# Redistributing the rotary stage of the second attention over VectorE, GpSimd and ScalarE

## The chip, the cores and the metric

The kernel runs on one core of a Trainium2 chip. A core has five engines with queues of their own: TensorE (PE, with its weight loads as PEld), VectorE (DVE), ScalarE (ACT), GpSimd (POOL) and SyncE (SP), which here issues nearly all DMAs. The metric is the device time of one execution in microseconds; a time given as a median is over several executions.

## The reference

Eight sequences of 512 tokens of width 256 pass seven stages: a routed feed-forward network, an attention with 8 heads, the routed network again, a feed-forward network with four-bit rounding (fp4), an attention with 16 query heads over 4 key/value heads of size 64, and the fp4 network again. The change is in the second attention. Cut to what matters:

```python
x = layernorm(x)
q = (x @ Wq).reshape(B, L, 16, 64);  k = (x @ Wk).reshape(B, L, 4, 64);  v = (x @ Wv).reshape(B, L, 4, 64)
# cos, sin [L, 64], both halves equal; rotate_half(t) = concat([-t2, t1])
q = q * cos + rotate_half(q) * sin
k = k * cos + rotate_half(k) * sin
attn = softmax(einsum(q, k) * 64 ** -0.5)          # 4 query heads share a key head
out = einsum(attn, v).reshape(B, L, 1024) @ Wo     # added to x
```

With t1 and t2 the halves of a head, the rotation is low = t1 * cos - t2 * sin and high = t2 * cos + t1 * sin.

## The kernel before

Everything is written by hand: each stage is five functions, one for each engine, with semaphores between them; an engine carries out its instructions in the order of its function. Between stages all engines meet at a barrier. The activations x stay in SBUF throughout.

TensorE multiplies float32 in three passes. Each operand is split into a rounded part hi (type fp32r) and a remainder lo = value - hi, also rounded, and `matmul3` (L140 to L144) adds hi x hi, hi x lo and lo x hi. So every operand needs a copy that rounds and a subtraction.

**The rotation stage** (class Qkv1, about 1974 to 2268 us of the profile) goes over 8 batches. In each, VectorE normalises 512 tokens (`ln_moments` L110, with a power on GpSimd at L138, then `ln_normalise` L124), TensorE transposes them (L1785), ACT and VectorE split them (`xT_hi` L1668, `xT_lo` L1721), and TensorE forms 5 groups of 128 x 512 pairs: group 0 holds the keys, groups 1 to 4 the queries. A group n has two PSUM banks, a with the lower halves of its heads and b with the upper ones, and slot n % 2. Then the values (L1816 to L1818) follow. For each group:

- VectorE multiplies b by sin (L1727) and a by cos (L1730), both read from PSUM.
- ACT copies a (L1676) and b (L1678) to SBUF.
- GpSimd multiplies these by sin (L1639) and cos (L1642), and makes the sums low (L1645) and high (L1648).
- ACT rounds low and high (L1684, L1686), VectorE makes their remainders (L1736, L1739), and SP stores all four planes to the DRAM tensor qk_d (L1623).

The tables of cos and sin exist twice, for queries with the factor 1/8 and for keys without it. TensorE takes group n when VectorE and ACT have read group n - 2.

**The attention stage** (class Attn1, from 2268 to about 3160 us) goes through steps g, four for each of 128 heads: TensorE forms scores (L2015), VectorE their maximum (L1958), ACT the exponential (L1929), GpSimd divides by the row sum (L1908, from L1968's reciprocal), TensorE transposes (L2023) from nine steps later on, ACT and VectorE split (L1935, L1962), TensorE multiplies by v (L2038). The output matrix Wo is loaded in it after the first four heads' queries (L1880), split by ACT after step 6 (L1918, L1919) and by VectorE after step 8 (L1982), and used at once by `project_out` (L1998, L2000).

`ln_moments` also copies the means of `ln_stats` into `ln_mean` (L117), which nothing reads. All stages use it.

Of the kernel before, what the change touches and what calls it, by code (L numbers as in the profile page):

```python
# [14 lines left out]
F32 = mybir.dt.float32  # L15
# [68 lines left out]
def macaron(nc, emb, l0, ffn0, l1, ffn1, tables, out):  # L84
    with ExitStack() as ctx:
# [9 lines left out]
        ln_mean = sb("ln_mean", [P, TT], F32)  # L95
        ln_var = sb("ln_var", [P, TT], F32)
# [13 lines left out]
        def ln_moments(dve, S, b, batch=None):  # L110
# [5 lines left out]

            nc.vector.tensor_copy(ln_mean[:, :], ln_stats[:, :, 1])  # L117
# [1462 lines left out]
        class Qkv1:  # L1580
            R = Layout(rounded, 0, R_ELEMS)
            F = Layout(plain, 0, F_ELEMS)
            w_hi, w_lo = R.take(KD, WQKV), R.take(KD, WQKV)
# [4 lines left out]
            cos, sin = F.take(2, SEQ), F.take(2, SEQ)  # L1588
# [5 lines left out]
            ab_ps = psum[:, 2:6, :]  # L1594
            v_ps = psum[:, 6:8, :].rearrange("p a (t d) -> p (a t) d", d=D)
            SEMS = ("raw tables w_hi w_lo " + LN_SEMS + " xT_ps xT_hi xT_lo ab_ps ab_sb turned crossed low high"
                    " hi lo v_ps v_hi v_lo st0 st1 vst0 vst1")

        NGRP1 = 1 + H1 // 4
        QK1 = (KV1 + H1) * D1  # L1600

# [11 lines left out]
        def qkv1_sync(sp, S):  # L1613
            A = Qkv1
            wq, wk, wv, _ = l1
# [4 lines left out]
            for n in range(NGRP1 * NBATCH):  # L1620
                b, c = divmod(n, NGRP1)
                sp.wait_ge(S["lo"], 2 * (n + 1))
# [6 lines left out]
            for i in range(2):  # L1629
                sp.wait_ge(S[f"st{i}"], 16 * NGRP1 * NBATCH // 2)  # L1630
                sp.wait_ge(S[f"vst{i}"], 16 * NBATCH // 2)

        def qkv1_gpsimd(pool, S):
            A = Qkv1

            def turn(n):
                which, at = (1 if n % NGRP1 == 0 else 0), n % 2
                pool.wait_ge(S["ab_sb"], 2 * n + 1)
                nc.gpsimd.tensor_tensor(A.a_sb[:, at], A.a_sb[:, at], A.sin[:, which], ALU.mult  # L1639
                                        ).then_inc(S["crossed"], 1)  # L1640
                pool.wait_ge(S["ab_sb"], 2 * n + 2)
                nc.gpsimd.tensor_tensor(A.b_sb[:, at], A.b_sb[:, at], A.cos[:, which], ALU.mult  # L1642
                                        ).then_inc(S["crossed"], 1)
                pool.wait_ge(S["turned"], 2 * (n + 1))
                nc.gpsimd.tensor_tensor(A.low[:, at], A.low[:, at], A.high_sin[:, at], ALU.subtract  # L1645
                                        ).then_inc(S["low"], 1)
                pool.wait_ge(S["crossed"], 2 * (n + 1))
                nc.gpsimd.tensor_tensor(A.b_sb[:, at], A.b_sb[:, at], A.a_sb[:, at], ALU.add).then_inc(S["high"], 1)  # L1648

            ln_gpsimd(pool, S, 0)  # L1650
            pool.wait_ge(S["tables"], 2 * 16)
            for b in range(NBATCH):
                for c in range(NGRP1):
                    if c == 1 and b + 1 < NBATCH:
                        ln_gpsimd(pool, S, b + 1)
                    turn(NGRP1 * b + c)

        def qkv1_scalar(act, S):
            A = Qkv1
            act.wait_ge(S["raw"], 3 * 16)  # L1660
            for hi, raw in halves_first(A.w_hi):
                nc.scalar.activation(hi, raw, ACT.Copy).then_inc(S["w_hi"], 1)
# [7 lines left out]
            def copy_out(n):  # L1670
                at = n % 2
                act.wait_ge(S["ab_ps"], n + 1)
                act.wait_ge(S["lo"], max(2 * (n - 1), 0))
                if n < 2:
                    act.wait_ge(S["w_lo"], 3)
                nc.scalar.activation(A.a_sb[:, at], A.ab_ps[:, 2 * at], ACT.Copy).then_inc(S["ab_sb"], 1)  # L1676
                act.wait_ge(S["turned"], 2 * n + 1)
                nc.scalar.activation(A.b_sb[:, at], A.ab_ps[:, 2 * at + 1], ACT.Copy).then_inc(S["ab_sb"], 1)  # L1678

            def hi(n):  # L1680
                at = n % 2
                act.wait_ge(S[f"st{at}"], 16 * (n // 2))
                act.wait_ge(S["low"], n + 1)
                nc.scalar.activation(A.out[:, at, 0], A.low[:, at], ACT.Copy).then_inc(S["hi"], 1)  # L1684
                act.wait_ge(S["high"], n + 1)
                nc.scalar.activation(A.out[:, at, 1], A.b_sb[:, at], ACT.Copy).then_inc(S["hi"], 1)  # L1686
# [9 lines left out]

            xT_hi(0)
            for b in range(NBATCH):
                for c in range(NGRP1):
                    n = NGRP1 * b + c  # L1700
                    copy_out(n)
                    if n:
                        hi(n - 1)
                    if c == 2 and b + 1 < NBATCH:
                        xT_hi(b + 1)
                v_hi(b)
            hi(NGRP1 * NBATCH - 1)

        def qkv1_vector(dve, S):
            A = Qkv1  # L1710

            def xn_free(eng, b):
                eng.wait_ge(S["xT_ps"], max(b - 1, 0))

            def normalise(b):
                ln_normalise(dve, S, b, A.xn[:, b % 2], xn_free)
# [42 lines left out]
            for b in range(NBATCH):  # L1759
                for c in range(NGRP1):  # L1760
                    n = NGRP1 * b + c
                    turn(n)
                    if c == 0 and b:
                        v_lo(b - 1)
                    if n:
                        lo(n - 1)
# [380 lines left out]
```

## Time and profile before

| | us |
|---|---|
| median of 3 executions (lowest, highest) | 3510.67 (3501.77, 3512.93) |
| the profiled execution's own time | 3505.2 |
| its span | 3503.5 |
| PE busy | 2958.1 (84%) |
| VectorE busy | 2512.9 (72%) |
| ACT busy | 1920.7 (55%) |
| GpSimd busy | 1473.3 (42%) |

Times in the trace are counted from the start of the span. Shares are over the whole program with its seven stages; the change touches mainly two of them, so stretches of these are read apart. In a row of waits the engine named first waited for the instruction behind the arrow; in a row of a timeline the square brackets give the idle time before it and its releaser. L numbers are lines of the kernel before.

### The profile page before, as it was taken

What the parts mean: (1) busy time and instruction counts of PE and PEld (TensorE: products, weight loads), DVE (VectorE), ACT (ScalarE), POOL (GpSimd) and SP (SyncE); (2) the same over time, 40 slices, a digit from 0 to 9 for tenths busy, and PEclk for the clock granted to TensorE, in tenths of its full rate; (3) what the DMA queues carried; (4) which work ended last, traced back from release to release, by engine and by line L of the source; (5) the groups of instructions that cost most, each with busy time, mean ns of one, the idle gap of its engine ahead of it and who ended that gap; (6) DMA issues with size and microseconds to landing.
All of it is one profiled execution on the core that took longest, in us unless ns stands there. A gap on an engine that the chain in (4) does not pass through costs nothing. (4 is left out here: it accounts for less than half of the span.)

```text
span 3503.5 us, 52805 instructions
## 1 busy us (share of the span) xinstructions
PE 2958.1 (84%) x17660; PEld 2500.9 (71%) x17660; DVE 2512.9 (72%) x4676; ACT 1920.7 (55%) x4017; POOL 1473.3 (42%) x1367
## 2 busy tenths in 40 slices
PE   7999968888888799994777766479999999996786
PEld 6889856666666688983777645357777777775776
DVE  6433467777777653347898788668888888887986
ACT  4444446666667444442333333368888888872332
POOL 3200422222221130032444498756676666663443
PEclk9999979999999899996898887789999999998898
DMA  5557300000000124641100144542222222201001
GB/s 170 203 188 266 112 19 1 0 0 0 0 0 1 64 84 171 219 148 47 46 0 0 55 189 178 204 104 71 69 68 73 67 73 66 74 22 50 0 0 48
DMA packets 120381, 276.06 MB, mean 79 GB/s; under 512 B 20086, under 2 KB 55926, under 8 KB 113270
## 3 DMA queue, kind: packets, MB, share of 16 engines
q1 hardware_dynamic: 108662, 178.27, 15.7%
q0 software_dynamic: 11520, 95.24, 7.4%
q8 instruction: 112, 1.84, 0.2%
q14 instruction: 87, 0.71, 0.1%
HBM read 182.87 MB, written 90.58 MB: 78 GB/s over the span
## 5 line engine op out<-in xcount | busy, mean ns | idle before, releaser
L142 PE MATMUL psum<-rounded 128*128 128x512 f32 (+3 forms) x1856 | 680.3, 367 | 49.5 <-DVE rounded L550 9.4
L143 PE MATMUL psum<-rounded 128*128 128x512 f32 (+3 forms) x1856 | 657.7, 354 | 0.0
L144 PE MATMUL psum<-rounded 128*128 128x512 f32 (+3 forms) x1856 | 656.3, 354 | 0.0
L1908 POOL TENSOR_TENSOR plain<-plain 128x512 f32<-128x512 f32 x512 | 520.9, 1049 | 263.8 <-DVE plain L1968 263.8
L556 DVE TENSOR_TENSOR rounded<-plain,rounded 128x512 fp32r<-128x512 f32 x272 | 187.6, 690 | 379.7 <-ACT rounded L373 373.3
L1958 DVE TENSOR_REDUCE plain<-psum 128x1 f32<-128x512 f32 x512 | 351.1, 686 | 145.0 <-PE psum L2015 132.3
L1929 ACT ACTIVATE plain<-psum,plain 128x512 f32<-128x512 f32 x512 | 353.8, 691 | 168.1 <-DVE plain L1958 167.8
L142 PEld LDWEIGHTS psum<-rounded 128*128 128x128 f32 (+1 forms) x1856 | 376.4, 203 | 89.4 <-issue 40.4
L144 PEld LDWEIGHTS psum<-rounded 128*128 128x128 f32 (+1 forms) x1856 | 373.1, 201 | 34.5
L143 PEld LDWEIGHTS psum<-rounded 128*128 128x128 f32 (+1 forms) x1856 | 375.1, 202 | 24.1
L2015 PE MATMUL psum<-rounded 128*128 128x512 f32 x1024 | 323.1, 398 | 47.2 <-DMA rounded<-qk_d 27.2
L1962 DVE TENSOR_TENSOR rounded<-psum,rounded 128x512 fp32r<-128x512 f32 x512 | 347.2, 678 | 7.0 <-ACT rounded L1935 6.4
L2023 PEld LDWEIGHTS psum<-ident,plain 128*128 128x128 f32 x2048 | 226.2, 141 | 136.6 <-issue 84.1
L2038 PE MATMUL psum<-rounded 128*128 128x512 f32 x1024 | 321.8, 395 | 0.5 <-DVE rounded L1962 0.5
L2023 PE MATMUL psum<-ident,plain 128*128 128x128 f32 x2048 | 316.2, 277 | 5.9 <-DVE rounded L1962 4.6
L694 PE MATMUL psum<-rounded 128*128 128x256 f32 x1088 | 310.7, 286 | 9.5 <-DVE x L570 8.7
L1935 ACT ACTIVATE rounded<-psum 128x512 fp32r<-128x512 f32 x512 | 304.2, 594 | 8.1 <-PE psum L2038 7.2
L696 PE MATMUL psum<-rounded 128*128 128x256 f32 x1088 | 307.2, 282 | 0.0
L695 PE MATMUL psum<-rounded 128*128 128x256 f32 x1088 | 306.8, 282 | 0.0
L138 POOL TENSOR_TENSOR ln_rstd<-ln_var,half_neg 128x4 f32<-128x4 f32 x52 | 56.9, 1095 | 582.3 <-DVE ln_var L122 582.3
L2015 PEld LDWEIGHTS psum<-rounded 128*128 128x128 f32 x1024 | 194.5, 191 | 96.1 <-issue 44.1
L1357 POOL TENSOR_TENSOR plain<-plain 128x704 f32<-128x704 f32 x64 | 121.5, 1899 | 311.5 <-ACT plain L1303 311.5
(193 smaller groups left out, 6775.0 us busy)
## 6 DMA issues: line engine op xcount, KB each, us to landing
qk_d<-rounded SPq DMA_DIRECT2D x40, 1024.0 KB, 4.2
rounded<-qk_d SPq DMA_DIRECT2D x512, 64.0 KB, 2.0
rounded<-qk_d SPq DMA_DIRECT2D x128, 128.0 KB, 2.7
y_sorted<-plain SPq DMA_DIRECT2D x19, 512.0 KB, 3.9
plain<-x_sorted SPq DMA_DIRECT2D x18, 512.0 KB, 11.1
v_d<-rounded SPq DMA_DIRECT2D x8, 1024.0 KB, 6.2
rounded<-v_d SPq DMA_DIRECT2D x32, 256.0 KB, 3.3
plain<-in_L_ffn_w_dram SPq DMA_DIRECT2D x4, 1024.0 KB, 6.7
```

The costliest lines, as they stand in the source:

```text
L142: nc.tensor.matmul(out_, w_hi, v_hi, start=start, stop=False)
L143: nc.tensor.matmul(out_, w_hi, v_lo, start=False, stop=False)
L144: return nc.tensor.matmul(out_, w_lo, v_hi, start=False, stop=stop)
L694: nc.tensor.matmul(out_, hi, w2_hi[:, s, :], start=start, stop=False, skip_group_check=True)
L696: last = nc.tensor.matmul(out_, lo, w2_hi[:, s, :], start=False, stop=stop, skip_group_check=True)
L1908: nc.gpsimd.tensor_tensor(pr, pr, A.r_sum[:, at:at + 1].to_broadcast([P, SEQ]), ALU.mult).then_inc(S["norm"], 1)
L1929: nc.scalar.activation(A.prob[:, h % 3, i, :], A.s_ps[:, e % 2, :], ACT.Exp, bias=A.neg_max[:, at:at + 1], accum_out=A.row_sum[:, at:at + ...
L1958: nc.vector.tensor_reduce(A.neg_max[:, at:at + 1], A.s_ps[:, g % 2, :], AX.X, ALU.max, negate=True).then_inc(S["neg_max"], 1)
L1962: nc.vector.tensor_tensor(A.pT_lo[:, t % 2, :], A.pT_ps[:, t % 2, :], A.pT_hi[:, t % 2, :].bitcast(F32), ALU.subtract).then_inc(S["pT_lo"], 1)
L2015: last = nc.tensor.matmul(A.s_ps[:, g % 2, :], A.q[:, n % A.NQ, i * P:(i + 1) * P], A.k[:, n // 4 % A.NK, part, :], start=part == 0, stop= ...
L2023: last = nc.tensor.transpose(A.pT_ps[:, t % 2, j * P:(j + 1) * P], A.prob[:, n % 3, j, i * P:(i + 1) * P], ident[:, :])
L2038: last = nc.tensor.matmul(A.o_ps[:, n % 2, :], A.v[:, n // 4 % A.NK, i, :], part[:, a % 2, :], start=i == 0 and m == 0, stop=i == QT1 - 1 ...
```

## The change

- `turn(n)` on VectorE makes two products of both banks at once: `by_cos` (a and b by cos) and `by_sin` (a and b by sin), each 128 x 1024 out of PSUM into SBUF. It waits for `lo` of group n - 2. The two copies of ACT out of PSUM and the two products of GpSimd are gone.
- GpSimd makes the two sums of every group in place in `by_cos`, and after them the remainder of the group before (128 x 1024 into the rounded output). `on_vector(n)` is False for every n, so the branches for sums on VectorE are not used.
- ACT rounds both sums in one operation of 1024 elements. It also normalises x, by `ln_rstd` and `ln_shift` = -mean * rstd, which VectorE forms.
- The factor 1/8 moves from the tables into Wq: ACT scales the raw query weights ahead of `w_hi`. The tables have one plane each.
- Wo is loaded at the start of the rotation stage and split in it: by ACT at n = 7 and by VectorE at n = 8. The attention stage finds `wo1` and `wo2` in place.
- `ln_mean` is copied only where the batch is a loop register.

```diff
+            if not isinstance(b, int):
+                nc.vector.tensor_copy(ln_mean[:, :], ln_stats[:, :, 1])
...
         class Qkv1:
+            wo1, wo2 = R.take(H1, D), R.take(H1, D)
...
-            low, high_sin = F.take(2, SEQ), F.take(2, SEQ)
-            a_sb, b_sb = F.take(2, SEQ), F.take(2, SEQ)
+            by_cos, by_sin = F.take(2, 2, SEQ), F.take(2, 2, SEQ)
+            raw_o = F.take(H1, D)
...
+        def on_vector(n):
+            return False
+        def sums_before(n):
+            return 2 * sum(on_vector(m) == on_vector(n) for m in range(n + 1))
...
         def qkv1_sync(sp, S):
             sp.dma_start(A.sin, tables[3]).then_inc(S["tables"], 16)
+            for half in range(2):
+                sp.dma_start(A.raw_o[D1 * half:D1 * (half + 1)],
+                             wo.rearrange("(h p) n -> p h n", p=D1)).then_inc(S["raw_o"], 16)
...
         def qkv1_gpsimd(pool, S):
             ln_gpsimd(pool, S, 0)
+            for n in range(NG + 1):
+                at = n % 2
+                if n % NGRP1 == 1 and n // NGRP1 + 1 < NBATCH:
+                    ln_gpsimd(pool, S, n // NGRP1 + 1)
+                if n < NG and not on_vector(n):
+                    pool.wait_ge(S["by_sin"], n + 1)
+                    nc.gpsimd.tensor_tensor(A.by_cos[:, at, 0], A.by_cos[:, at, 0], A.by_sin[:, at, 1], ALU.subtract
+                                            ).then_inc(S["sum"], 1)
+                    nc.gpsimd.tensor_tensor(A.by_cos[:, at, 1], A.by_cos[:, at, 1], A.by_sin[:, at, 0], ALU.add
+                                            ).then_inc(S["sum"], 1)
+                if n:
+                    at = (n - 1) % 2
+                    pool.wait_ge(S["hi"], n)
+                    nc.gpsimd.tensor_tensor(A.out[:, at, 2:4], A.by_cos[:, at], A.out[:, at, 0:2].bitcast(F32),
+                                            ALU.subtract).then_inc(S["lo"], 1)
 
         def qkv1_scalar(act, S):
+            def normalise(b):
+                act.wait_ge(S["ln_shift"], b + 1)
+                act.wait_ge(S["xT_ps"], max(b - 1, 0))
+                for t in range(TT):
+                    last = nc.scalar.activation(A.xn[:, b % 2, t, :], x[:, b * TT + t, :], ACT.Identity,
+                                                bias=ln_shift[:, t:t + 1], scale=ln_rstd[:, t:t + 1])
+                last.then_inc(S["xn"], 1)
...
             def hi(n):
                 at = n % 2
                 act.wait_ge(S[f"st{at}"], 16 * (n // 2))
+                act.wait_ge(S["summed" if on_vector(n) else "sum"], sums_before(n))
+                nc.scalar.activation(A.out[:, at, 0:2], A.by_cos[:, at], ACT.Copy).then_inc(S["hi"], 1)
...
+            normalise(0)
+            act.wait_ge(S["raw"], 3 * 16)
+            nc.scalar.activation(A.raw[:, :, D:QK1], A.raw[:, :, D:QK1], ACT.Copy, scale=scale).then_inc(S["scaled"], 1)
+            act.wait_ge(S["scaled"], 1)
+            for hi_, raw in halves_first(A.w_hi):
+                nc.scalar.activation(hi_, raw, ACT.Copy).then_inc(S["w_hi"], 1)
             xT_hi(0)
+            for n in range(NG + 1):
+                b, c = divmod(n, NGRP1)
+                if n:
+                    hi(n - 1)
+                if c == 1 and b + 1 < NBATCH:
+                    normalise(b + 1)
+                if c == 3 and b + 1 < NBATCH:
+                    xT_hi(b + 1)
+                if c == 0 and b:
+                    v_hi(b - 1)
+                if n == 7:
+                    act.wait_ge(S["raw_o"], 2 * 16)
+                    nc.scalar.activation(A.wo1, A.raw_o, ACT.Copy).then_inc(S["wo1"], 1)
+                    nc.scalar.activation(A.wo2[0:D1], A.raw_o[0:D1], ACT.Copy).then_inc(S["wo2"], 1)
 
         def qkv1_vector(dve, S):
+            def shift(b):
+                dve.wait_ge(S["ln_rstd"], b + 1)
+                dve.wait_ge(S["xn"], b)
+                nc.vector.scalar_tensor_tensor(ln_shift[:, :], ln_mv[:, :, 0], -1.0, ln_rstd[:, :], ALU.mult, ALU.mult
+                                               ).then_inc(S["ln_shift"], 1)
...
             def turn(n):
+                at = n % 2
                 dve.wait_ge(S["ab_ps"], n + 1)
+                dve.wait_ge(S["lo"], max(n - 1, 0))
+                cos, sin = (w.unsqueeze(1).to_broadcast([P, 2, SEQ]) for w in (A.cos, A.sin))
+                nc.vector.tensor_tensor(A.by_cos[:, at], A.ab_ps[:, at], cos, ALU.mult).then_inc(S["by_cos"], 1)
+                if not on_vector(n):
+                    nc.vector.tensor_tensor(A.by_sin[:, at], A.ab_ps[:, at], sin, ALU.mult).then_inc(S["by_sin"], 1)
+                    return
...
+            for n in range(NG):
+                b, c = divmod(n, NGRP1)
+                turn(n)
+                if c == 2 and b:
+                    v_lo(b - 1)
+                if b + 1 < NBATCH:
+                    if c == 0:
+                        moments(b + 1)
+                    if c == 1:
+                        shift(b + 1)
+                    if c == 3:
+                        xT_lo(b + 1)
+                if n == 8:
+                    dve.wait_ge(S["wo1"], 1)
+                    nc.vector.tensor_tensor(A.wo2[D1:], A.raw_o[D1:], A.wo1[D1:].bitcast(F32),
+                                            ALU.subtract).then_inc(S["wo2"], 1)
             v_lo(NBATCH - 1)
-            lo(NGRP1 * NBATCH - 1)
 
         def qkv1_tensor(pe, S):
             def group(n):
                 if n >= 2:
-                    pe.wait_ge(S["turned"], 2 * (n - 1))
-                    pe.wait_ge(S["ab_sb"], 2 * (n - 1))
+                    if on_vector(n - 2):
+                        pe.wait_ge(S["summed"], sums_before(n - 2))
+                    else:
+                        pe.wait_ge(S["by_sin"], n - 1)
```

## Rows read from the trace of the kernel before

**Rows 1.** The stores of the stage by line: count, ns min/median/max, first and last start in us.

```profile
L1623 SPq DMA_DIRECT2D qk_d<-rounded x40: 359/360/377, 2000.3 to 2260.3; - x40
```

**Rows 2.** Window of the rotation stage: busy us of each engine, granted clock, DMA share.

```profile
2034.00:2066.00 32.00, 20.91 (x92) 17.09 (x92) 28.24 (x37) 11.78 (x22) 28.25 (x20) 0.82 0.44 166
```

**Rows 3.** Longest wait from 2030 to 2258 us: total us, times, longest.

```profile
PE psum L1785 <- DVE plain L128: 77.9, 6, 13.0
```

**Rows 4.** Durations by line in the rotation stage: ns min/median/max.

```profile
L1727 DVE TENSOR_TENSOR plain<-psum,plain x40: 673/678/692, 1991.6 to 2249.5; 128x512 f32<-128x512 f32 x40
...
L1739 DVE TENSOR_TENSOR rounded<-plain,rounded x40: 693/1759/1789, 1998.5 to 2259.6; 128x512 fp32r<-128x512 f32 x40
...
L1645 POOL TENSOR_TENSOR plain<-plain x40: 1257/1726/1755, 1994.8 to 2256.4; 128x512 f32<-128x512 f32 x40
```

**Rows 5.** Window of the attention stage, columns as in rows 2.

```profile
2400.00:2600.00 200.00, 198.74 (x1200) 158.22 (x1199) 173.89 (x304) 163.22 (x390) 139.02 (x151) 1.00 0.25 69
```

**Rows 6.** Timeline of the rotation stage's end: start us, us, engine, line.

```profile
2256.45 1.26 POOL L1645 TENSOR_TENSOR plain<-plain 128x512 f32<-128x512 f32 x1
2257.67 1.26 POOL L1648 TENSOR_TENSOR plain<-plain 128x512 f32<-128x512 f32 x1
...
2259.62 0.69 DVE L1739 TENSOR_TENSOR rounded<-plain,rounded 128x512 fp32r<-128x512 f32 x1
```

**Rows 7.** Durations by line of other sizes and inputs, columns as in rows 4.

```profile
L1357 POOL TENSOR_TENSOR plain<-plain x64: 1702/1724/2375, 1672.2 to 3472.7; 128x704 f32<-128x704 f32 x64
...
L1908 POOL TENSOR_TENSOR plain<-plain x512: 1033/1041/5272, 2282.1 to 3149.3; 128x512 f32<-128x512 f32 x171
...
L1755 DVE TENSOR_TENSOR rounded<-plain,rounded x3: 685/1486/1492, 1981.5 to 1984.4; 128x1280 fp32r<-128x1280 f32 x2, 128x512 fp32r<-128x512 f32 x1
```

**Rows 8.** Timeline of the rotation stage's start, several engines.

```profile
1980.25 2.95 ACT L1662 ACTIVATE rounded<-plain 128x1280 fp32r<-128x1280 f32 x3 [11.84 <-DMA plain<-in_L_attn_Wv_dram]
...
1986.39 0.77 PE L142 MATMUL psum<-rounded 128*128 128x512 f32 x1 [5.74 <-DVE rounded L1721]
...
1991.10 0.40 PE L144 MATMUL psum<-rounded 128*128 128x512 f32 x1
...
1991.63 0.69 DVE L1727 TENSOR_TENSOR plain<-psum,plain 128x512 f32<-128x512 f32 x1 [5.39 <-PE psum L144]
1992.24 0.68 DVE L1730 TENSOR_TENSOR plain<-psum,plain 128x512 f32<-128x512 f32 x1
```

**Rows 9.** Timeline, the handovers of the first layer norm.

```profile
1975.96 0.17 DVE L122 TENSOR_SCALAR ln_var<-ln_mv 128x4 f32<-128x4 f32 x1
1976.21 1.01 POOL L138 TENSOR_TENSOR ln_rstd<-ln_var,half_neg 128x4 f32<-128x4 f32 x1 [10.18 <-DVE ln_var L122]
1977.25 1.38 DVE L128 TENSOR_SCALAR plain<-x,ln_mv,ln_rstd 128x256 f32<-128x256 f32 x4 [1.12 <-POOL ln_rstd L138]
```

**Rows 10.** Timeline of the attention stage's fill, several engines.

```profile
2282.07 4.03 POOL L1908 TENSOR_TENSOR plain<-plain 128x512 f32<-128x512 f32 x4 [23.14 <-DVE plain L1968]
...
2283.38 0.19 ACT L1929 ACTIVATION_READ_ACCUMULATOR plain<-psum,plain 128x1 f32 x1
2291.39 3.62 ACT L1918 ACTIVATE rounded<-plain 128x4096 fp32r<-128x4096 f32 x1 [7.82 <-DMA plain<-in_L_attn_Wo_dram]
...
2298.42 0.67 ACT L1929 ACTIVATE plain<-psum,plain 128x512 f32<-128x512 f32 x1
...
2301.36 4.42 DVE L1982 TENSOR_TENSOR rounded<-plain,rounded 64x4096 fp32r<-64x4096 f32 x1
...
2301.40 8.27 POOL L1908 TENSOR_TENSOR plain<-plain 128x512 f32<-128x512 f32 x4 [15.30 <-DVE plain L1968]
...
2306.53 0.69 ACT L1929 ACTIVATE plain<-psum,plain 128x512 f32<-128x512 f32 x1 [4.48 <-DVE plain L1958]
...
2307.69 0.69 ACT L1929 ACTIVATE plain<-psum,plain 128x512 f32<-128x512 f32 x1
```

**Rows 11.** The copy of the means, by line, columns as in rows 4.

```profile
L117 DVE COPY ln_mean<-ln_stats x52: 169/170/1026, 6.5 to 3415.7; 128x4 f32<-128x4 f32 x52
```

More of the change, by code:

```diff
@@ L1587, in macaron @@
             xn = F.take(2, TT, D)
-            cos, sin = F.take(2, SEQ), F.take(2, SEQ)
+            cos, sin = F.take(SEQ), F.take(SEQ)
             at = F.at
-            low, high_sin = F.take(2, SEQ), F.take(2, SEQ)
-            a_sb, b_sb = F.take(2, SEQ), F.take(2, SEQ)
+            by_cos, by_sin = F.take(2, 2, SEQ), F.take(2, 2, SEQ)
+            raw_o = F.take(H1, D)
             raw = arena_view(plain, at, KD, WQKV)
             xT_ps = psum[:, 0:2, :]
-            ab_ps = psum[:, 2:6, :]
+            ab_ps = psum[:, 2:6, :].rearrange("p (s a) n -> p s a n", a=2)
             v_ps = psum[:, 6:8, :].rearrange("p a (t d) -> p (a t) d", d=D)
-            SEMS = ("raw tables w_hi w_lo " + LN_SEMS + " xT_ps xT_hi xT_lo ab_ps ab_sb turned crossed low high"
-                    " hi lo v_ps v_hi v_lo st0 st1 vst0 vst1")
+            SEMS = ("raw scaled raw_o tables w_hi w_lo wo1 wo2 " + LN_SEMS + " ln_shift xT_ps xT_hi xT_lo ab_ps by_cos by_sin"
+                    " sum summed hi lo v_ps v_hi v_lo st0 st1 vst0 vst1")
         NGRP1 = 1 + H1 // 4
         QK1 = (KV1 + H1) * D1
+        NG = NGRP1 * NBATCH
+        def on_vector(n):
+            return False
+        def sums_before(n):
+            return 2 * sum(on_vector(m) == on_vector(n) for m in range(n + 1))
         def halves_first(w):
@@ L1709, in qkv1_vector, with moments @@
         def qkv1_vector(dve, S):
             A = Qkv1
[L1712 to L1716, printed above, removed]
+            def moments(b):
+                for t in range(TT):
+                    last = nc.vector.bn_stats(ln_stats[:, t, :], x[:, b * TT + t, :])
+                last.then_inc(S["ln_stat"], 1)
+                dve.wait_ge(S["ln_stat"], b + 1)
+                for t in range(TT):
+                    last = nc.vector.bn_aggr(ln_mv[:, t, :], ln_stats[:, t, :])
+                last.then_inc(S["ln_mv"], 1)
+                dve.wait_ge(S["ln_mv"], b + 1)
+                nc.vector.tensor_scalar(ln_var[:, :], ln_mv[:, :, 1], EPS, None, ALU.add).then_inc(S["ln_var"], 1)
@@ L1758, in qkv1_vector @@
             dve.wait_ge(S["w_lo"], 3)
[L1759 to L1766, printed above, removed]
-                    if b + 1 < NBATCH:
-                        if c == 0:
-                            ln_moments(dve, S, b + 1)
-                        if c == 1:
-                            normalise(b + 1)
-                        if c == 3:
-                            xT_lo(b + 1)
+            for n in range(NG):
+                b, c = divmod(n, NGRP1)
[13 more added lines that the diff above has]
+                                            ALU.subtract).then_inc(S["wo2"], 1)
             v_lo(NBATCH - 1)
-            lo(NGRP1 * NBATCH - 1)
         def qkv1_tensor(pe, S):
```

112 lines of the change are left out of this document (19 added, 93 removed).

## The prediction

> **What bounds the kernel now.** I read the page's engine shares first, then the stage by its stores and in windows, its waits, its groups of instructions, and last single instructions in order of time, there and where the next stage fills. The stage forms 40 groups (8 batches by 5) of rotated queries or keys. The stores of qk_d start at 2000.3 and 2260.3 us [rows 1]: 260.0 / 39 = 6.67 us a group. In a window PE is busy 21 of 32 us, VectorE 28, GpSimd 28, ACT 12 [rows 2]. So VectorE and GpSimd bind it together; the largest waits are PE's for VectorE's normalise, 77.9 us in six [rows 3]. They slow each other: L1739 takes 0.69 us at best and 1.76 in the median, L1645 1.26 and 1.73 [rows 4]; the products that read PSUM stay at 0.68 [rows 4]. GpSimd has four operations a group, and its 28.25 us in a window of 32 / 6.67 = 4.8 groups make 5.9 each [rows 2]. The attention stage behind it is bound by PE at full clock, 198.7 of 200 us [rows 5], except while it fills.
>
> **The change, part by part.**
>
> *GpSimd's share.* It gives up two products of 512 elements and takes the remainder, 1024 elements: four times 512 as before. Nothing on VectorE with two SBUF inputs remains in the steady loop, so I price it unhindered. Late in the stage, where VectorE is idle, L1645 and L1648 take 1.26 us, started 1.22 apart [rows 6]. For 1024: 704 elements of two full inputs take 1.72 [rows 7], so (1.724 - 1.26) / 192 = 2.42 ns an element, and 1.26 + 512 x 0.00242 = 2.50 us. Sums and remainder: 1.23 + 1.23 + 2.50 = 4.96 us, against 5.9. No row has GpSimd's subtraction writing the rounded type; ends are 4.1 (four at the 1.04 of L1908, whose second input is one broadcast column [rows 7]) and 6.9 (four at the hindered 1.73 of L1645). I take 4.96, the rows with the same kind of inputs.
>
> *VectorE's share.* Two products of 1024 elements from PSUM. 512 take 0.68 [rows 4], 1280 take 1.49 and 512 of the same line 0.685 [rows 7]: (1.49 - 0.685) / 768 = 1.05 ns an element, hence 1.22 us. The two, back to back with the 0.08 by which L1730 starts before L1727's end [rows 8], come to 2.36 us (ends 2.2 and 2.6: two times twice 0.60 less overlap, two times twice 0.68).
>
> *The new loop.* Here the sum is decided. turn(n) now waits for lo of group n-2, since by_cos has two slots and the remainder still reads the old one. GpSimd issues per step: sums of n, then lo(n-1). So lo(n-2) is the last thing GpSimd does before the sums of n, and these wait for turn(n), which waits for that lo. The two engines take turns: VectorE's 2.36 us and GpSimd's 4.96 never overlap. Handovers: GpSimd to VectorE 0.03 (L138 ends 1977.22, L128 starts 1977.25), VectorE to GpSimd 0.08 (L122 ends 1976.13, L138 starts 1976.21) [rows 9]. Period: 0.03 + 2.36 + 0.08 + 4.96 = **7.43 us**, against 6.67.
>
> *What lies beside it.* VectorE's statistics (1.4 + 0.4 + 0.2), shift, xT_lo and v_lo (1.28 each) run while GpSimd has its 4.96 us; lo(n-1) finds hi(n-1) done (about 1.05 us of ACT, with a whole period free); a store lands in 4.2 us (DMA issues of the page) and its slot is asked for after one turn and two sums, 4.9 us, with slack behind it. The power on GpSimd (1.02) runs during turn. PE at its lower level (1.2 GHz; the stage has 0.82 granted on average [rows 2]) issues the twelve products of group 0 from 1986.39 to 1991.10, 0.43 us apart [rows 8]: 5.1 us a group, about 2 for eight transposes, 5.1 for the values, some 33 us a batch against 37. I followed batch b at the lower level: x transposed by 11.1 us after the end of turn(5b), group 5b+3 ready at 16.3 and asked for at 19.9; group 5b+5 ready at 31.8 and asked for at 34.8. Hidden, with 3 us left; if that cover is gone it costs what is over, seven times. ACT's normalise adds four short operations in front of PE's transposes, felt only by these 3 us; the time of L128 that VectorE is rid of is worth nothing once VectorE waits.
>
> *Start.* ACT scales wq (2048 elements) ahead of w_hi. Three w_hi copies of 1280, 1280 and 512 elements take 2.95 us and 4096 take 3.62 [rows 8, 10]; at 0.84 ns an element and about 0.18 of start that makes 1.90 us. It sits between the landing of the weights (1980.25) and the first group (1986.39) [rows 8]: +1.9 us. ln_shift and normalise(0) take about 0.3 more than L128, hidden under the same landing. The two Wo loads are queued behind all that the start needs; ends 0 and 3 us, I take 0.
>
> *Chain of the stage.* turn(0) at 1991.63 [rows 8] + 1.9 = 1993.5, to 1996.0; statistics to 1998.0; turn(1) to 2000.5; sums to 2003.0; lo(0) to 2005.5. From there 37 periods to the start of turn(39): 2280.4. wo2 on VectorE (64x4096, two SBUF inputs) now falls at n = 8. Beside it four L1908 took 8.27 us, without it 4.03 [rows 10]: 4.2 us that GpSimd loses, now in the loop: 2284.6. Then turn, sums, lo(38), lo(39): 2.4 + 0.1 + 2.5 + 2.5 + 2.5 = 10.0, 2294.6. Before, L1739 ends at 2259.62 + 0.69 = 2260.3 [rows 6]. **+34.3 us.** ACT's wo1 and wo2 (7.2 us) delay hi(7), which has 8 us more than it needs.
>
> *Attention stage.* ACT stops exponentials at group 6 to prepare Wo: the sixth ends at 2283.4, the Wo transfers hold ACT till 2291.39, two copies take 3.6 each, the seventh starts at 2298.42; then L1982 holds VectorE 4.42 us and the tenth starts at 2306.53 [rows 10]. Without it the seventh starts once its maximum is there, at about 2284.8, the tenth at 2288.3 at the pace of the pairs before: 18 us earlier, less about 2 (an estimate), as the eleventh came only 1.2 us behind the tenth [rows 10], off a backlog. Nothing catches up later, as PE is bound from there on [rows 5]. **-16 us**; ends -13.6 (ACT's stall alone) and -18.
>
> *ln_mean copies.* 52 of 0.17 us in the median [rows 11], 12 of them in loops, which stay. All are beside other work but at stage starts: -1 us (ends 0 and -7).
>
> *Sum:* 34.3 - 16 - 1 = +17.3 us on the profiled execution's 3505.2 (span 3503.5 and 1.7 around it): 3522.5. That execution lies 5.5 under the median shown. I put the sum on the mean of all four times of before, 3507.6: **3525 us**.
>
> *A rule against the change.* L1645 unhindered takes 1.26 us and L1727 0.68, for like work. The Trainium skill (GPSIMD Engine Reference, Engine selection) puts elementwise work with two inputs on VectorE, GpSimd being about twice as slow; the trace agrees, 1.26 / 0.69 = 1.8.
>
> **The rivals.**
>
> *A. GpSimd's operations run at the rate of L1908, 1.04 per 512: faster.* For it: this is GpSimd's commonest operation. Against: its second input is one column, and all with two full inputs take 2.4 ns an element. Block 4.1, period 6.57: 37 x 0.86 = 32 us less, 3525 - 32 = 3493. It decides from a block under 4.5 us (period 6.96), where the loop's loss equals the gain in attention. The Trainium skill (GPSIMD Engine Reference, Elementwise — side-by-side cycle accounting) has 4497 ns for a sum of 2048 elements; as an estimate from that page the block is 4.5 us, the whole about as long as before: no change in place of the rows' +17.
>
> *B. The change does what it says and the engines overlap.* Had turn(n) not to wait for lo(n-2), GpSimd would bind at 4.96 us a group: 37 x 2.47 = 91 us less, about 3434. The removal of the port contention speaks for it: L1739 and L1645 both go slow together [rows 4]. The Trainium skill (SBUF — State Buffer, SBUF: two separate sides) says that pair is an exclusive lock between GpSimd and a VectorE operation with two SBUF inputs; the trace agrees, 8.27 against 4.03 beside L1982. Against it the order of issue, which leaves no other schedule.
>
> *C. PE becomes late at the turn of each batch*, x transposed late behind ACT's normalise at the lower clock. At 2 us over, seven times: 3539. Against: 3 us of slack.
>
> *D. The attention stage gives little back*: its fill then waits for q and k loads (none is late there now, but the exponentials then run 15 us ahead of today's) or its PE is at the lower clock longer. With 5 us instead of 16: 3536.
>
> **How the numbers follow.** Forecast 0.62, A 0.09, B 0.04, C 0.10, D 0.15. The forecast's own range: a period off by 0.25 is 9 us, attention 2, wo2 and the start 3, the spread of the times before 5: 3513 to 3540. The range for 8 in 10 takes in C and D and some of the way to A: 3507 to 3545. A measurement of this kernel tells 0.3%, 10.5 us, from no change. Faster: A, B: 0.13. Same: the forecast's low end (0.15) and a little of A to D: 0.18. Slower: 0.69.
>
> **What would show it.** Right: in the new trace the stores 7.4 us apart; the by_sin products ending just before GpSimd's sums, by_cos starting at the end of a remainder; GpSimd busy two thirds of the stage, VectorE a little over half; no wait of 15 us in the fill of attention. Wrong: stores 6.6 apart or less, remainders much off 2.5 us, or the longest waits in the stage being PE's for xn.

## The result and the profile after

The changed kernel takes 3523.3 us in the median of six executions (3519.6 to 3528.3) against 3506.7 us of the kernel before (3501.8 to 3512.9). The ratio is 1.0048, with a 95% interval of 1.0033 to 1.0063: slower by 0.5%. The profiled execution took 3522.05 us, its span is 3519.2 us.

Where the time went shows in the first DMA of each stage. This is the timeline of SyncE's queue in the changed kernel (start, us, line):

```profile
1972.98 0.40 SPq L1628 DMA_DIRECT2D plain<-in_L_attn_Wk_dram  x1
...
2301.60 1.72 SPq L1883 DMA_DIRECT2D rounded<-qk_d  x4
...
3181.15 3.04 SPq L1258 DMA_DIRECT2D rounded<-w_split  x6
```

And the same three in the kernel before:

```profile
1973.99 0.40 SPq L1617 DMA_DIRECT2D plain<-in_L_attn_Wk_dram  x1
...
2268.03 1.81 SPq L1861 DMA_DIRECT2D rounded<-qk_d  x4
...
3164.98 2.98 SPq L1257 DMA_DIRECT2D rounded<-w_split  x6
```

The differences of neighbours are the stages' lengths. Rotation: 294.0 us before, 328.6 after, **+34.6**. Attention: 897.0 before, 879.6 after, **-17.4**. With -1.0 ahead of them and -0.5 behind, the span is 15.7 us longer.

The rotation stage by line: count, ns min/median/max, first and last start in us, forms. The first row is the stores, as in [rows 1]; the others are turn's two products, the two sums and the remainder.

```profile
L1637 SPq DMA_DIRECT2D qk_d<-rounded x40: 359/360/1701, 2005.1 to 2293.4; - x40
...
L1752 DVE TENSOR_TENSOR plain<-psum,plain x40: 1211/1225/1226, 1993.0 to 2283.8; 128x1024 f32<-128x1024 f32 x40
...
L1754 DVE TENSOR_TENSOR plain<-psum,plain x40: 1208/1215/1216, 1994.1 to 2285.0; 128x1024 f32<-128x1024 f32 x40
...
L1656 POOL TENSOR_TENSOR plain<-plain x40: 1261/1280/1312, 1995.4 to 2286.3; 128x512 f32<-128x512 f32 x40
L1658 POOL TENSOR_TENSOR plain<-plain x40: 1258/1278/1297, 1996.6 to 2287.5; 128x512 f32<-128x512 f32 x40
L1663 POOL TENSOR_TENSOR rounded<-plain,rounded x40: 2341/2376/2416, 2002.7 to 2291.0; 128x1024 fp32r<-128x1024 f32 x40
```

The products of VectorE (1024 elements in 1.22 us, where 512 took 0.68) and the sums and remainders of GpSimd are faster for their work than before: no operation of GpSimd with 512 elements takes the 1.73 us of [rows 4] any more. Yet the stores come 288.3 / 39 = 7.39 us apart, in place of 6.67. The timelines of VectorE and of GpSimd over one period, late in the stage, tell why:

```profile
2254.33 1.22 DVE L1752 TENSOR_TENSOR plain<-psum,plain 128x1024 f32<-128x1024 f32 x1 [5.06 <-POOL rounded L1663]
2255.47 1.21 DVE L1754 TENSOR_TENSOR plain<-psum,plain 128x1024 f32<-128x1024 f32 x1
2261.71 1.23 DVE L1752 TENSOR_TENSOR plain<-psum,plain 128x1024 f32<-128x1024 f32 x1 [5.02 <-POOL rounded L1663]
...
2256.77 1.28 POOL L1656 TENSOR_TENSOR plain<-plain 128x512 f32<-128x512 f32 x1 [2.54 <-DVE plain L1754]
2258.00 1.27 POOL L1658 TENSOR_TENSOR plain<-plain 128x512 f32<-128x512 f32 x1
2259.23 2.37 POOL L1663 TENSOR_TENSOR rounded<-plain,rounded 128x1024 fp32r<-128x1024 f32 x1
```

VectorE starts its two products 0.1 us after GpSimd has ended a remainder (2259.23 + 2.37 = 2261.60, then 2261.71), and idles 5.0 us for the next. GpSimd starts its sums 0.09 us after VectorE's second product (2255.47 + 1.21 = 2256.68, then 2256.77), and idles 2.54 us. Between 2254.33 and 2261.71, one period of 7.38 us, one of the two always stands. In the window from 2077 to 2225 us (columns as in [rows 2]) VectorE is busy 46% and GpSimd 68%, where [rows 2] has 88% for both:

```profile
2077.00:2225.00 148.00, 97.29 (x368) 77.66 (x368) 67.77 (x98) 37.22 (x52) 100.92 (x64) 0.78 0.45 171
```

The attention stage's gain lies in its fill. In [rows 10] the last part of the sixth exponential ends at 2283.6 and the seventh starts at 2298.4. In the changed kernel's timeline the sixth, its last part and the seventh are:

```profile
2316.10 0.69 ACT L1938 ACTIVATE plain<-psum,plain 128x512 f32<-128x512 f32 x1
2316.69 0.19 ACT L1938 ACTIVATION_READ_ACCUMULATOR plain<-psum,plain 128x1 f32 x1
2318.06 0.69 ACT L1938 ACTIVATE plain<-psum,plain 128x512 f32<-128x512 f32 x1 [1.19 <-DVE plain L1965]
```

The stop of 15 us is now 1.2 us. That is 13.7 of the 17.4 us; the rest fits the subtraction L1982, which no longer holds VectorE for 4.42 us there, but no run measures it apart.

### The profile page after: what moved, and what is told of

It reads as the page before. It is cut to its first block and busy times, and to the rows that moved or that the text cites. A ratio compares the mean times of both kernels' runs of the same rounds, so it can differ in the third digit from the quotient of the medians.

```text
span 3519.2 us, 52516 instructions
## 1 busy us (share of the span) xinstructions
PE 2976.2 (85%) x17660; PEld 2509.9 (71%) x17660; DVE 2412.8 (69%) x4538; ACT 1889.8 (54%) x3930; POOL 1426.8 (41%) x1327
## 5 line engine op out<-in xcount | busy, mean ns | idle before, releaser
L143 PE MATMUL psum<-rounded 128*128 128x512 f32 (+3 forms) x1856 | 688.7, 371 | 110.8 <-DVE rounded L1744 38.6
L144 PE MATMUL psum<-rounded 128*128 128x512 f32 (+3 forms) x1856 | 664.9, 358 | 0.0
L145 PE MATMUL psum<-rounded 128*128 128x512 f32 (+3 forms) x1856 | 662.7, 357 | 0.0
## 6 DMA issues: line engine op xcount, KB each, us to landing
plain<-x_sorted SPq DMA_DIRECT2D x18, 512.0 KB, 11.4
```

The costliest lines, as they stand in the source:

```text
L143: nc.tensor.matmul(out_, w_hi, v_hi, start=start, stop=False)
L144: nc.tensor.matmul(out_, w_hi, v_lo, start=False, stop=False)
L145: return nc.tensor.matmul(out_, w_lo, v_hi, start=False, stop=stop)
```

## The experiments

All were timed in three rounds beside the kernel before; ratios are to the kernel before of the same chip, with 95% intervals. Differences between kernels of different chips carry the spread of the kernel before, whose medians lie between 3503.8 and 3510.0 us. The lengths of the two stages are read from profiles as above, one profile for each kernel, and are free of that.

| kernel | median us | ratio (interval) | rotation us | attention us |
|---|---|---|---|---|
| before | 3506.7 | 1 | 294.0 | 897.0 |
| changed | 3523.3 | 1.0048 (1.0033, 1.0063) | 328.6 | 879.6 |
| e1, third slot of by_cos | 3451.2 | 0.9838 (0.9821, 0.9854) | 252.0 | 878.3 |
| e2, by_sin first | 3486.9 | 0.9939 (0.9922, 0.9956) | 289.8 | 878.5 |
| e3, all sums on VectorE | 3463.2 | 0.9869 (0.9853, 0.9886) | 265.5 | 878.3 |
| e4, before with Wo early | 3493.1 | 0.9953 (0.9937, 0.9970) | 300.9 | 878.7 |
| e5, SP's order | 3523.8 | 1.0061 (1.0044, 1.0077) | 326.6 | 878.4 |
| e6, e1 and SP's order | 3447.0 | 0.9836 (0.9819, 0.9852) | 253.5 | 879.0 |
| e7, e6 and layer norm earlier | 3440.2 | 0.9820 (0.9804, 0.9837) | 245.0 | 878.6 |
| e8, e3 and SP's order | 3433.9 | 0.9805 (0.9788, 0.9821) | 242.1 | 878.3 |
| e10, e8 and layer norm earlier | 3425.2 | 0.9776 (0.9760, 0.9792) | 231.1 | 879.0 |
| e9, e7 and two of five sums on VectorE | 3427.2 | 0.9782 (0.9766, 0.9799) | 228.4 | 879.4 |
| e11, e9 and a third output slot | 3405.4 | 0.9715 (0.9696, 0.9734) | 211.6 | 876.9 |

### Is it the loop of turn, sums and remainder? A third slot (e1)

```diff
-            by_cos, by_sin = F.take(2, 2, SEQ), F.take(2, 2, SEQ)
+            by_cos, by_sin = F.take(3, 2, SEQ), F.take(2, 2, SEQ)
...
-                dve.wait_ge(S["lo"], max(n - 1, 0))
+                dve.wait_ge(S["lo"], max(n - 2, 0))
```

All uses of by_cos take slot n % 3, and the plain arena is 32 elements larger.

> The changed kernel with a third slot of by_cos, so that turn(n) waits for the remainder of group n-3 in place of n-2; nothing else is different. Serial-loop theory (the 7.38 us period is VectorE's 2.36 plus GpSimd's 4.86 plus handovers, only because the slot comes free late): the two overlap, GpSimd binds at 4.9 us plus a fifth of the 1.0 us power, period about 5.1 us, 37 x 2.3 = 85 us less than the changed kernel's 3523: about 3440, possibly 10 more for stores queued behind the values' store. Rival, PE is what holds the stage (33 us a batch at its lower clock): period 6.6, about 3494. Rival, handing over between engines or contention is what costs: no change, 3523.

Measured: 3451.2 us, 72 less than the changed kernel. One buffer of 4 KB a partition turns the change from 0.5% slower to 1.6% faster. The two rivals (3494 and 3523) fall. In this stretch of e1's timeline GpSimd goes from one group to the next without standing, while VectorE works beside it:

```profile
2084.92 2.41 POOL L1664 TENSOR_TENSOR rounded<-plain,rounded 128x1024 fp32r<-128x1024 f32 x1
2087.28 1.29 POOL L1657 TENSOR_TENSOR plain<-plain 128x512 f32<-128x512 f32 x1
2088.53 1.27 POOL L1659 TENSOR_TENSOR plain<-plain 128x512 f32<-128x512 f32 x1
2089.75 2.35 POOL L1664 TENSOR_TENSOR rounded<-plain,rounded 128x1024 fp32r<-128x1024 f32 x1
```

From one remainder to the next is 4.83 us. A batch took 27.4 us (L1753 at 2083.24 and 2110.66) where 25.5 were expected (five times 4.9 and the power), and the waits of e1 between 2030 and 2190 us name what came in (total us, times, longest):

```profile
ACT rounded L1689 <- DMA qk_d<-rounded: 82.2, 20, 7.8
...
PE psum L1808 <- ACT plain L1675: 45.3, 6, 7.8
DVE plain L1753 <- PE psum L145: 28.7, 11, 4.4
```

PE stands 7.5 us in each batch for ACT's normalise, and ACT for stores. Both are taken up below.

### How much of the loop is each product? by_sin first (e2)

```diff
                 dve.wait_ge(S["ab_ps"], n + 1)
-                dve.wait_ge(S["lo"], max(n - 1, 0))
                 cos, sin = (w.unsqueeze(1).to_broadcast([P, 2, SEQ]) for w in (A.cos, A.sin))
+                if not on_vector(n):
+                    dve.wait_ge(S["sum"], max(2 * (n - 1), 0))
+                    nc.vector.tensor_tensor(A.by_sin[:, at], A.ab_ps[:, at], sin, ALU.mult).then_inc(S["by_sin"], 1)
+                    dve.wait_ge(S["lo"], max(n - 1, 0))
+                    nc.vector.tensor_tensor(A.by_cos[:, at], A.ab_ps[:, at], cos, ALU.mult).then_inc(S["by_cos"], 1)
+                    return
```

GpSimd's sums and PE wait for both products.

> The changed kernel with the two products of turn(n) in the other order: by_sin first, which waits only for the sums of group n-2, then by_cos, which waits for the remainder of n-2. Two slots as before. Serial-loop theory: one product of 1.14 us leaves the loop, period 7.38 - 1.14 = 6.24 us, 37 x 1.14 = 42 us less: about 3481. If GpSimd is slowed by a VectorE product beside its remainder, less of it. Rival (the loop is not what binds): 3523.

Measured: 3486.9 us, 36 less than the changed kernel; its stage is 38.8 us shorter than the changed kernel's 328.6. Nothing was removed and no buffer added: one product left the loop. Its period shows in e2's timeline of VectorE, by_cos at 2094.49, 2100.75 and 2106.96:

```profile
2094.49 1.23 DVE L1756 TENSOR_TENSOR plain<-psum,plain 128x1024 f32<-128x1024 f32 x1 [1.61 <-POOL rounded L1664]
...
2100.75 1.23 DVE L1756 TENSOR_TENSOR plain<-psum,plain 128x1024 f32<-128x1024 f32 x1 [1.19 <-POOL rounded L1664]
...
2106.96 1.23 DVE L1756 TENSOR_TENSOR plain<-psum,plain 128x1024 f32<-128x1024 f32 x1 [3.79 <-POOL rounded L1664]
```

6.26 and 6.21 us, for the 6.24 that the loop gives. Once in each batch it is more (7.17 from 2081.02 to 2088.19: `xT_lo` came late, because ACT's rounding ahead of `xT_hi` had stood 10.5 us for a store), which takes some of the gain.

### GpSimd out of the sums (e3)

```diff
         def on_vector(n):
-            return False
+            return True
```

> The changed kernel with on_vector(n) True for every group: by_sin is written back into PSUM, and VectorE makes both sums from one SBUF and one PSUM input; GpSimd keeps the remainders alone. Serial-loop theory: the remainder of n-2 (2.4 us, behind 1.06 us of ACT) is done within turn(n-1), so VectorE binds: 1.2 + 1.2 + 0.6 + 0.7 and 1.0 a group for its other work, about 4.8 us, 95 us less than the changed kernel: about 3428. Rival, PE at its lower clock binds: 6.6, about 3494. Rival, dependent VectorE operations stall between each other by 0.5 us each: period 6.3, about 3485.

Measured: 3463.2 us, 60 less than the changed kernel, but 35 more than expected; the stores came 228.6 / 39 = 5.86 us apart. None of the three figures fits. The operations themselves were as priced (start of one turn to the next 3.7 us when nothing waited), so a wait had come in. In e3's timelines of ACT and GpSimd:

```profile
2079.90 1.06 ACT L1688 ACTIVATE rounded<-plain 128x1024 fp32r<-128x1024 f32 x1 [10.46 <-DMA qk_d<-rounded]
...
2081.03 4.87 POOL L1663 TENSOR_TENSOR rounded<-plain,rounded 128x1024 fp32r<-128x1024 f32 x2 [9.14 <-ACT rounded L1688]
```

A rounding stood 10.5 us for a store, though a store of e3 lands in 4.7 us in the median. The order of SP's instructions accounts for it: behind group 5b+4 it waits for v_lo(b) to store the values of batch b, and VectorE comes to v_lo(b) only after turn(5b+7). The stores of groups 5b+5 and 5b+6 queue behind it, and ACT's rounding of 5b+7 waits for the first of them. e5 and e8 test that.

### Wo alone (e4)

The kernel before, with raw_o loaded behind the tables, `wo1` and `wo2` made at n = 7 and n = 8 of the rotation stage, and nothing of it in the attention stage:

```diff
+                    if n == 7:
+                        act.wait_ge(S["raw_o"], 2 * 16)
+                        nc.scalar.activation(A.wo1, A.raw_o, ACT.Copy).then_inc(S["wo1"], 1)
+                        nc.scalar.activation(A.wo2[0:D1], A.raw_o[0:D1], ACT.Copy).then_inc(S["wo2"], 1)
...
-                if g == 6:
-                    prepare_wo()
```

> The kernel before with one part of the change alone: Wo is loaded and split in the rotation stage (ACT at n = 7, VectorE at n = 8), nothing of it in the attention stage. Theory: the attention stage is 17 us shorter (879.6 in place of 897.0 us), and the rotation stage, where VectorE and GpSimd bind, grows by the 4.4 us of VectorE's subtraction and up to 4 more for GpSimd standing beside it: in all 9 to 13 us less than before, about 3496. Rival, the attention stage gains only because the changed rotation stage hands over differently: no change against before, or up to 8 us more.

Measured: ratio 0.9953, 16.5 us less (10.6 to 22). By the stages, attention is 18.3 us shorter and rotation 6.8 us longer, 11.4 less together (wo2 now stands in the rotation stage). So this part of the change is good by itself, and its gain in attention does not hang on the rest: all kernels with it have 877 to 880 us there.

### SP's order on the changed kernel (e5)

```diff
-                if c == NGRP1 - 1:
-                    sp.wait_ge(S["v_lo"], 2 * (b + 1))
-                    sp.dma_start(v_d[b], A.v[:, b % 2].rearrange("p h t d -> p h (t d)").bitcast(F32)
-                                 ).then_inc(S[f"vst{b % 2}"], 16)
+                vb = b - 1 if c == 2 else b
+                if (c == 2 and b) or n == NG - 1:
+                    sp.wait_ge(S["v_lo"], 2 * (vb + 1))
+                    sp.dma_start(v_d[vb], A.v[:, vb % 2].rearrange("p h t d -> p h (t d)").bitcast(F32)
+                                 ).then_inc(S[f"vst{vb % 2}"], 16)
```

> The changed kernel with SP's queue in another order: the values' store of batch b is issued behind the store of group 5b+7, in place of ahead of that of 5b+5; before, SP stood at it till VectorE had the values' remainder after turn(5b+7), and ACT's roundings waited 82 us in 14 for stores behind it. Theory (these waits lie beside the serial loop, save 0.9 us of GpSimd): ACT's waits for stores vanish, the period stays 7.38 us, the time stays at that of the changed kernel, 3523, 0 to 5 us less. Rival (the late stores are part of the period): 10 us or more less.

Measured: 3523.8 us, and ratio 1.0061 (1.0044 to 1.0077), which holds the 1.0048 of the changed kernel. The stage is 2.0 us shorter. The waits of ACT for stores, 81.9 us in 14 in the changed kernel, are not among e5's. Waits of up to 13.5 us cost next to nothing: they stood beside the serial loop. Only the longest reached into it. In the changed kernel's timelines:

```profile
2243.32 1.06 ACT L1688 ACTIVATE rounded<-plain 128x1024 fp32r<-128x1024 f32 x1 [13.45 <-DMA qk_d<-rounded]
...
2244.45 2.35 POOL L1663 TENSOR_TENSOR rounded<-plain,rounded 128x1024 fp32r<-128x1024 f32 x1 [0.94 <-ACT rounded L1688]
...
2246.91 1.22 DVE L1752 TENSOR_TENSOR plain<-psum,plain 128x1024 f32<-128x1024 f32 x1 [0.73 <-POOL rounded L1663]
```

GpSimd waited 0.9 us for the rounding, and by_cos came 8.32 us after the one at 2238.59. In e5 no period but that of wo2 is longer than 7.5 us.

e5 also settles what wo2 costs. VectorE's subtraction of 64x4096 and GpSimd's second sum beside it, in e5's timeline:

```profile
2053.55 4.42 DVE L1796 TENSOR_TENSOR rounded<-plain,rounded 64x4096 fp32r<-64x4096 f32 x1
...
2053.63 5.48 POOL L1659 TENSOR_TENSOR plain<-plain 128x512 f32<-128x512 f32 x1
```

GpSimd loses 5.48 - 1.27 = 4.2 us. In the changed kernel it was the other way round: xT_lo came late, behind ACT's wait for a store, and then turn(9) behind the subtraction:

```profile
2054.13 1.29 DVE L1744 TENSOR_TENSOR rounded<-psum,rounded 128x512 fp32r<-128x512 f32 x2 [2.14 <-ACT rounded L1682]
2055.45 5.72 DVE L1795 TENSOR_TENSOR rounded<-plain,rounded 64x4096 fp32r<-64x4096 f32 x1
2061.21 1.22 DVE L1752 TENSOR_TENSOR plain<-psum,plain 128x1024 f32<-128x1024 f32 x1
```

by_cos starts at 2061.21, 11.57 us after the one at 2049.64: 4.2 us over a period too. The subtraction, 4.42 us in e5, shows 5.72 here: it begins at 2055.45, while a remainder of GpSimd (2054.52 to 2056.89) is still running, and ends 4.3 us after that.

### What comes next in the three-slot kernel (e6, e7)

e6 is e1 with e5's order.

> The kernel with three slots of by_cos and the other order of SP's stores. With three slots the batch took 27.4 us against GpSimd's 25.4, PE stood 7.5 us in each batch for ACT's normalise, and ACT waited for late stores. Theory (what is left is x transposed late, behind the statistics that wait for GpSimd's power): the stores change little, 0 to 5 us less than three slots alone (3451). Rival (late stores hold back xT_hi and so PE): about 2 us a batch, 14 less, 3437.

Measured: 3447.0 us and a ratio (0.9836) equal to e1's 0.9838; the stage is 1.6 us longer. The order of stores alone brings nothing here; the theory holds.

e7 moves the layer norm of the next batch one group forward on each engine:

```diff
-                if n % NGRP1 == 1 and n // NGRP1 + 1 < NBATCH:
+                if n % NGRP1 == 0 and n // NGRP1 + 1 < NBATCH:
                     ln_gpsimd(pool, S, n // NGRP1 + 1)
...
+                if c == 4 and b + 2 < NBATCH:
+                    moments(b + 2)
                 if b + 1 < NBATCH:
                     if c == 0:
-                        moments(b + 1)
-                    if c == 1:
                         shift(b + 1)
```

The same in ACT's function (normalise at c == 0, behind v_hi), moments(1) ahead of the loop, and by_sin waits for the sums of its slot.

> The same, and the layer norm of the next batch one group earlier: statistics after group 4 of the batch ahead, power ahead of the sums of group 0, shift and normalise at group 0. Theory: PE has x in time, GpSimd binds alone at 5 x 4.87 + 1.0 = 25.4 us a batch, 2 us a batch less than three slots alone: about 3436. Rival (PE's own work at a clock between its levels holds 27 us a batch): 3451.

Measured: 3440.2 us, 4 over the expected 3436; the stage is 8.6 us shorter than e6's, where 15 were expected. PE's waits for normalise are no longer among the longest; in their place it now stands for x's remainder, about 4 us in each batch (total us, times, longest, from 2030 to 2190 us):

```profile
PE psum L143 <- DVE rounded L1746: 25.8, 6, 6.8
```

Of the 2 us a batch that were expected, about half came.

### SP's order where VectorE binds (e8, e10)

e8 is e3 with e5's order.

> Sums of all groups on VectorE (as in the third run) with the other order of SP's stores. There the groups took 5.86 us in place of the 4.8 expected; ACT waited for stores (50 us) and GpSimd for ACT (76 us). Theory (the queue of SP behind the values' store turned what was expected): about 5.0 us a group, 30 us less than the 3463 of that run: 3433. Rival (PE's transposed x and clock are what held it): at most 5 us less, 3458.

Measured: 3433.9 us. The stage fell from 265.5 to 242.1 us by a change of the order in which SP issues the same DMAs. It is the same edit that was worth nothing in e5: there the loop covered it, here nothing did.

e10 adds e7's earlier layer norm.

> Sums of all groups on VectorE, the other order of SP's stores, and the layer norm one group earlier. In the eighth run a batch took 26.9 us, with VectorE standing 3.8 us for PE, whose transposes stood 4.8 us for ACT's normalise. Theory: with x in time VectorE binds alone, five turns of 3.72 and 4.4 us of other work, 23.0 us a batch; 3.9 x 7.5 = 29 us less than that run's 3434: 3405. Rival (PE takes the place, at a clock between its levels): 25 us a batch, 3420.

Measured: 3425.2 us. The batch took 193.9 / 39 x 5 = 24.9 us, the rival's number but not its reason. The waits of e10:

```profile
DVE plain L1753 <- POOL rounded L1664: 9.6, 5, 1.9
DVE plain L1753 <- PE psum L145: 1.7, 1, 1.7
```

VectorE stands for the remainder, 1.9 us in each batch, and hardly for PE: the 23.0 us of its own work that the expectation had, and 1.9, are 24.9. The remainder is that of group 5b, and it is late by e10's own edit. The timelines of one batch:

```profile
2102.63 2.08 ACT L1675 ACTIVATE plain<-x,ln_shift,ln_rstd 128x256 f32<-128x256 f32 x4 [3.64 <-DVE ln_shift L1739]
2104.62 1.04 ACT L1689 ACTIVATE rounded<-plain 128x1024 fp32r<-128x1024 f32 x1
...
2105.73 4.76 POOL L1664 TENSOR_TENSOR rounded<-plain,rounded 128x1024 fp32r<-128x1024 f32 x2 [3.52 <-ACT rounded L1689]
...
2108.22 1.23 DVE L1753 TENSOR_TENSOR plain<-psum,plain 128x1024 f32<-128x1024 f32 x1 [1.90 <-POOL rounded L1664]
```

ACT's normalise, moved ahead by a group, now stands directly in front of the rounding of group 5b and takes 2.08 us; the rounding, the remainder and the turn that waits for it follow without a gap. The rounding waits for no store there. No run puts normalise behind that rounding.

### Sums divided, and a third output slot (e9, e11)

e9 is e7 with `on_vector(n)` true for groups 1 and 4 of each batch.

> Three slots of by_cos, the other order of SP's stores, the layer norm one group earlier, and the sums of groups 1 and 4 of each batch on VectorE, the others on GpSimd. Theory (each engine's own busy time is what is left): GpSimd 3 x 4.87 + 2 x 2.36 + 1.0 = 20.3 us a batch, VectorE 3 x 2.27 + 2 x 3.72 + 4.4 = 18.7; against 26.5 in the seventh run 6.2 x 7.5 = 46 us less than its 3440: 3394. Rival (the loop of store, rounding and remainder over two output slots, or PE, holds 24 us a batch): 3421.

Measured: 3427.2 us, 33 over the theory and 6 over the rival: each engine's own work is not what is left, and a batch took 191.7 / 39 x 5 = 24.6 us. ACT's waits for stores were 84.0 us in 28 from 2030 to 2190 us, though SP's order was in place. e11 adds a third slot of `out`, with a third semaphore for its stores:

```diff
-            out = R.take(2, 4, SEQ)
+            out = R.take(3, 4, SEQ)
...
-                act.wait_ge(S[f"st{at}"], 16 * (n // 2))
+                at = n % 3
+                act.wait_ge(S[f"st{at}"], 16 * (n // 3))
```

> The kernel of the tenth run's partner with mixed sums (groups 1 and 4 on VectorE), and a third slot of the rounded output, so that a rounding waits for the store of group n-3. There the batch took about 24 us against some 20 of busy time, and ACT waited 84 us in 28 for stores. Theory (store, rounding and remainder over two slots hold it, and through xT_hi behind them PE): ACT's waits for stores nearly vanish and the batch takes 21 to 22 us, 2.5 x 7.5 = 19 us less than 3427: 3408. Rival (PE, and VectorE's own order, are already the limit): at most 5 us less.

Measured: 3405.4 us, ratio 0.9715 (0.9696 to 0.9734): 2.85% less than the kernel before. ACT's waits for stores in the same window are 9.5 us in 7, so of the rival's two parts the two output slots were the larger one. The stores come 171.9 / 39 = 4.41 us apart. The window of e11 from 2040 to 2180 us has GpSimd busy 90%, VectorE 83%, PE 80%:

```profile
2040.00:2180.00 140.00, 111.62 (x532) 89.93 (x532) 116.19 (x161) 54.96 (x75) 126.54 (x74) 0.92 0.77 291
```

## Why the prediction was right, and where it was not

- **The loop.** Period 7.43 us forecast; 7.38 in the stretch shown, and from by_cos of group 2 (2005.21) to that of group 39 (2283.83) 278.6 us, less the 4.2 of wo2, over 37: 7.42 (7.39 without the 0.9 us of the one late rounding). e1 and e2 show that it is the wait of turn(n) for lo of n - 2: another slot or one product outside changes the time as the loop says.
- **Its terms.** VectorE's pair: 1.22 us each, as forecast. Sums: 1.28 instead of 1.26. The remainder is 2.38 us instead of 2.50: L1357's size step [rows 7] gave 2.42 ns an element, while from L1656 to L1663 it is (2.376 - 1.280) / 512 = 2.14. Handover from GpSimd to VectorE: 0.10 instead of 0.03; the row taken [rows 9] was of another pair of operations. The last two work against each other and leave 0.05 us a period. VectorE was to be busy a little over half of the stage; it was 46% in the window above.
- **The stage.** +34.3 forecast, +34.6 measured. The start came 2.3 us later in the stage, not 1.9, and the way from turn(2) to turn(39) took 278.6 us, not 279.1: errors of this size cancelled, which is luck, but each is under 1 us.
- **Attention.** -16 forecast, -17.4 measured; -18.3 in e4. Every kernel with Wo early has 17.4 to 20.1 us less than before there, so the 2 us taken off for the backlog were too much, as far as one profile of each kernel tells.
- **ln_mean.** -1 forecast. The rotation stage did begin 1.0 us earlier, but among the profiles of the experiments, whose earlier stages are all the same as the changed kernel's except for e4, that start lies between 1970.85 and 1979.71. The term is not resolved.
- **The step that failed: the stores.** The prediction had a store landing in 4.2 us and "slack behind it". It followed the store's transfer but not SP's queue. Behind the wait for v_lo(b), moved in VectorE's order from c = 0 to c = 2, two groups' stores stand, and ACT waited 81.9 us for them, 13.5 in one. The path of the time ran there only once, for 0.9 us, so the sum was hardly touched (e5). In e3 the same oversight cost 23 us of the stage (265.5 against 242.1 us in e8).
- **wo2.** The price of 4.2 us was right. The mechanism told, GpSimd held beside the subtraction, was that of e5; in the changed kernel turn(9) stood behind it on VectorE, because of that same queue.
- **ACT's normalise.** Priced as four short operations; they take 0.59 us each, 2.07 together, against 0.41 a piece on VectorE alone (L128). Hidden in the changed kernel; in e1 they are part of the 7.5 us that PE stands in a batch, and in e10 they hold VectorE for 1.9.
- **The rivals.** A (cheap GpSimd) is out by the rows of L1656, L1658 and L1663: sums and remainder take 4.83 us together, not 4.1, nor the 4.5 of the estimate beside it. B (overlap) is what e1 made true: 77 us off the stage, not 91, as PE's late x then counts. C's place was right and its slack real. For the turn at 2105.58, the first of a batch, TensorE's four groups of three products end at 2102.7, 2.9 us ahead, although ACT had stood 12.2 us for a store in front of `xT_hi`. The only periods longer than 7.5 us are the one at wo2 and the 8.32 us named above, and neither is PE's. D is out by the attention stage's length.

## What to carry to other kernels

When work is moved from a loaded engine to another, write down the cycle of slot reuse first: who writes the slot, who reads it last, and what that reader's engine does in between. If the last reader's release stands directly ahead of the next use on the same engine, the two engines take turns, and a lower busy share of both is the sign of it; here a third slot was worth 77 us of the stage and the swap of two independent operations 39, though no operation became faster. Follow the DMA queue in the same way: a wait in it holds all stores behind it. Here it cost 0.9 us while the loop covered it, and 23 us once the loop was gone.

## What the runs showed of the hardware

Some of VectorE's operations on SBUF wait for an operation of GpSimd to end even when they are tiny. ln_var of 128x4 takes 0.17 us alone and 0.87 beside a sum of GpSimd in the changed kernel; in e1 ln_shift, 128x4, took 1.22 in place of 0.15:

```profile
2093.11 1.22 DVE L1739 SCALAR_TENSOR_TENSOR ln_shift<-ln_mv,ln_rstd 128x4 f32<-128x4 f32 x1 [2.25 <-POOL ln_rstd L139]
```

A sum of GpSimd, of the kind of [rows 6], began at 2093.04 and ended at 2094.30, and ln_shift ended with it, at 2094.33. Such a wait can last over more than one operation. In e7 ln_var, issued while a sum ran (2100.53 to 2101.82), stayed through the remainder that began 0.05 us before the sum's end:

```profile
2100.86 3.35 DVE L1735 TENSOR_SCALAR ln_var<-ln_mv 128x4 f32<-128x4 f32 x1
...
2101.77 2.41 POOL L1665 TENSOR_TENSOR rounded<-plain,rounded 128x1024 fp32r<-128x1024 f32 x1
```

It ended at 2104.21, the remainder at 2104.18. The Trainium skill (SBUF — State Buffer, SBUF: two separate sides) describes a pair of ports, shared with VectorE operations of two SBUF inputs, as taken for a whole instruction; for ln_shift, which has two, the trace agrees. The statistics L1726 (four in 1.40 us beside GpSimd's sums) were not held. Products that read PSUM on one side, with one SBUF input, were never held: 1.21 to 1.23 us in all 80, with GpSimd idle or not, and in e1, where they run beside it, too.
